# Edge passes of a graph network: gathers that take their indices in place, masks loaded behind the scan, two stores in flight

## The diff under test

Pool's gathers read their indices from the columns of `index` in SBUF, with fixed addresses and no loop, and wait only until PE has turned the group that had the same set. ACT reads the weights from `WE` in place. SP loads a mask for group g+6 once the scan of group g is done, in a step of its own ahead of the store. Stores have one semaphore for each of the two output buffers, and SP waits for the landing of store g after it has issued store g+1.

```diff
--- before.py
+++ after.py
@@ -204,7 +204,6 @@
         place_hi, place_lo, pay_hi, pay_lo, oh_place, oh_pay, no_places, digit_tmp = carve(
             YBASE, *[((ET,), F32)] * 4, ((2, GT, ET), BF16), ((2, GT, 2, P), BF16), ((P + ET,), BF16), ((3, ET), I32))
         idxbuf = sb("idxbuf", [P, SETS, GT], I32)
-        wbuf = sb("wbuf", [P, SETS, GT])
         maskbuf = sb("maskbuf", [P, SETS, GT * P], BF16)
         ident = sb("ident", [P, P])
         iota_p = sb("iota_p", [P, 1])
@@ -1167,9 +1166,10 @@
             op0, op1 = ops
             with Stage(nc, name) as st:
                 got = gathered
-                ready = [st.sem(f"ready{q}") for q in range(SETS)]
-                names = ("scaled", "turned", "scanned", "back", "pairs", "o_free", "stored", "go_pool", "go_act", "go_sp")
-                scaled, turned, scanned, back, pairs, o_free, stored, go_pool, go_act, go_sp = (st.sem(n) for n in names)
+                mask_in = [st.sem(f"mask_in{q}") for q in range(SETS)]
+                stored = [st.sem(f"stored{b}") for b in range(2)]
+                names = ("scaled", "turned", "scanned", "back", "pairs", "o_free")
+                scaled, turned, scanned, back, pairs, o_free = (st.sem(n) for n in names)
                 fm = st.stack.enter_context(nc.psum_tensor(f"{name}_fm", [P, 2, 2, GT * P], F32))
                 em = st.stack.enter_context(nc.psum_tensor(f"{name}_em", [P, 2, 2, D], F32))
                 side = beside(st, name)
@@ -1179,45 +1179,38 @@
                     return side[engine](eng) if engine in side else ([], [])
 
                 out_rows = PR[0:EP, :].rearrange("(t p) d -> p t d", p=P)
-                uses = 3 if weighted else 2
                 block = st.block()
 
                 @block.sync
                 def _(eng):
-                    def prefetch(g, q):
-
-                        eng.dma_start(idxbuf[:, q, :], index[:, ds(g * GT, GT)]).then_inc(ready[q], 16)
-                        eng.dma_start(maskbuf[:, q, :], mask[0:1, ds(g * (GT * P), GT * P)].broadcast_to([P, GT * P])).then_inc(ready[q], 16)
-                        if weighted:
-                            eng.dma_start(wbuf[:, q, :], WE[:, ds(g * GT, GT)]).then_inc(ready[q], 16)
+                    def prefetch(g, q, turn):
+                        eng.wait_ge(scanned, g - SETS + 3)
+                        eng.dma_start(maskbuf[:, q, :], mask[0:1, ds(g * (GT * P), GT * P)].broadcast_to([P, GT * P])).then_inc(mask_in[q], 16)
+
+                    def store(g, q, turn):
+                        eng.wait_ge(pairs, g * 2 + 6)
+                        eng.dma_start(out_rows[:, ds(g * GT, GT), :], O[:, q % 2, :, 0:D]).then_inc(stored[q % 2], 16)
+
+                    def landed(g, q, turn):
+                        eng.wait_ge(stored[q % 2], turn * (SETS // 2 * 16) + (q // 2 * 16 + 16))
+                        eng.sem_inc(o_free, 1)
 
                     for q in range(SETS):
-                        prefetch(q, q)
-
-                    def store(g, q):
-                        eng.wait_ge(pairs, g * 2 + 6)
-                        eng.sem_inc(go_sp, 1)
-                        eng.dma_start(out_rows[:, ds(g * GT, GT), :], O[:, q % 2, :, 0:D]).then_inc(stored, 16)
-                        if not isinstance(g, int) or g + SETS < NG:
-                            prefetch(g + SETS, q)
-                        eng.wait_ge(stored, g * 16 + 16)
-                        eng.sem_inc(o_free, 1)
-
+                        eng.dma_start(maskbuf[:, q, :], mask[0:1, q * (GT * P):(q + 1) * (GT * P)].broadcast_to([P, GT * P])).then_inc(mask_in[q], 16)
                     early, late = beside_on("sync", eng)
-                    pipelined(NG, SETS, eng, *early, (lambda g, q, turn: store(g, q), 0), *late, flat=flat)
-                    if "sync_end" in side:
-                        side["sync_end"](eng)
+                    pipelined(NG, SETS, eng, *early, (lambda g, q, turn: None if isinstance(g, int) and g < SETS else prefetch(g, q, turn), SETS),
+                              (store, 1), (landed, 0), *late, flat=flat)
 
                 @block.gpsimd
                 def _(eng):
-                    def gather(g, q, turn):
-                        eng.wait_ge(ready[q], turn * (16 * uses) + 16 * uses)
-                        eng.sem_inc(go_pool, 1)
+                    for g in range(NG):
+                        q = g % SETS
+                        if g >= SETS:
+                            eng.wait_ge(turned, g - SETS + 1)
                         for k in range(GT):
+                            t = g * GT + k
                             eng.indirect_dma_start(G[:, q * GT + k, 0:D], None, T,
-                                                   bass.IndirectOffsetOnAxis(ap=idxbuf[:, q, k:k + 1], axis=0)).then_inc(got[q].sem, 16)
-
-                    pipelined(NG, SETS, eng, (gather, 0))
+                                                   bass.IndirectOffsetOnAxis(ap=index[:, t:t + 1], axis=0)).then_inc(got[q].sem, 16)
 
                 @block.tensor
                 def _(eng):
@@ -1255,6 +1248,7 @@
                     eng.sem_inc(scanned, 1)
 
                     def scan(g, q, turn):
+                        eng.wait_ge(mask_in[q], turn * 16 + 16)
                         eng.wait_ge(turned, g + 1)
                         eng.wait_ge(pairs, g * 2 + 2)
                         eng.wait_ge(scanned, g + 2)
@@ -1276,7 +1270,8 @@
                     def scale(g, q, turn):
                         got[q].arrived(eng, turn * GT + GT)
                         for k in range(GT):
-                            last = eng.activation(G[:, q * GT + k, 0:D], G[:, q * GT + k, 0:D], ACT.Copy, scale=wbuf[:, q, k:k + 1])
+                            last = eng.activation(G[:, q * GT + k, 0:D], G[:, q * GT + k, 0:D], ACT.Copy,
+                                                  scale=WE[:, ds(g * GT + k, 1)])
                         last.then_inc(scaled, 1)
 
                     def evac(g, q, turn):
```

## What the kernel has to compute

```python
# network 0, three layers: rows scaled by the weight of the edge, summed by dst
m = f[src] * edge_w[:, None, None]
agg = jax.ops.segment_sum(m, dst, num_segments=n)
# network 1: theta(x_dst - x_src) + phi(x_src), relu, maximum by dst
out = jax.ops.segment_max(e, dst, num_segments=x.shape[0])
# network 3, three layers: the same, maximum by src
agg = jax.ops.segment_max(e, src, num_segments=N)
```

## Baseline

| | |
|---|---|
| time, median of 3 runs (lowest to highest) | 6918.08 us (6905.06 to 6921.12) |
| the profiled execution: its time, its span | 6923.75 us, 6921.8 us |
| mean granted clock of TensorE | 0.68 |
| PE busy | 3574.0 us (52%) |
| DVE busy | 3350.5 us (48%) |
| POOL busy | 3304.1 us (48%) |
| ACT busy | 1790.9 us (26%) |
| moved by DMA | 1039.33 MB, mean 150 GB/s |

### Profiler output for the unedited kernel

The page is one execution under the profiler, slowest core; times in us unless marked ns, Lnnn a source line. Parts: engine busy times, 40 slices in busy tenths (PEclk is TensorE's granted clock), DMA queues, the critical chain, the costliest instruction groups (busy, mean ns, idle before and its releaser), DMA issues. The chain is left out here.

```text
span 6921.8 us, 77457 instructions
## 1 busy us (share of the span) xinstructions
PE 3574.0 (52%) x17780; PEld 2926.9 (42%) x17780; DVE 3350.5 (48%) x7592; ACT 1790.9 (26%) x4041; POOL 3304.1 (48%) x3472
## 2 busy tenths in 40 slices
PE   5565555555555555655445552544454444644443
PEld 5554445554554443443323332443444344433342
DVE  6765444453554446666546666333343333433334
ACT  3444334442443331111222221211111111111111
POOL 4555355553555425544355553355534555245552
PEclk7666767777776777777666675656576666766665
DMA  4666456662665515555357773455534555245552
GB/s 121 189 184 190 119 160 176 173 179 90 178 178 164 161 43 147 161 150 148 105 145 204 204 211 88 124 161 163 164 100 133 164 169 164 85 140 164 166 164 77
DMA packets 968371, 1039.33 MB, mean 150 GB/s; under 512 B 303391, under 2 KB 846877, under 8 KB 968261
## 3 DMA queue, kind: packets, MB, share of 16 engines
q1 hardware_dynamic: 805076, 595.16, 29.3%
q0 software_dynamic: 163184, 442.91, 23.4%
HBM read 586.09 MB, written 449.35 MB: 150 GB/s over the span
## 5 line engine op out<-in xcount | busy, mean ns | idle before, releaser
L1217 POOL DMA_INDIRECT WORK<-table,idxbuf x2744 | 2598.8, 947 | 2785.5 <-DMA maskbuf<-low_src 929.2
L1262 DVE TENSOR_TENSOR_SCAN WORK<-maskbuf,WORK,e_fm 128x512 f32<-128x512 bf16 x1372 | 1679.0, 1265 | 1659.9 <-ACT WORK L1286 1270.5
L1232 PE MATMUL e_fm<-ident,WORK 128*128 128x128 f32 x5488 | 1149.2, 378 | 1665.0 <-DVE WORK L1262 648.1
L1232 PEld LDWEIGHTS e_fm<-ident,WORK 128*128 128x128 f32 x5488 | 948.4, 200 | 1823.4 <-issue 1269.8
L1286 ACT ACTIVATE WORK<-e_em 128x512 f32<-128x512 f32 x1372 | 784.2, 594 | 3256.3 <-remote 1468.9
L1241 PE MATMUL e_em<-ident,WORK 128*128 128x128 f32 x5488 | 1115.7, 367 | 812.6 <-ACT WORK L1286 481.2
L1241 PEld LDWEIGHTS e_em<-ident,WORK 128*128 128x128 f32 x5488 | 956.9, 197 | 886.3 <-ACT WORK L1286 487.8
L1279 ACT ACTIVATE WORK<-WORK,wbuf 128x256 f32<-128x256 f32 x1176 | 500.0, 498 | 482.7 <-DMA WORK<-table,idxbuf 443.2
L1614 POOL DMA_INDIRECT WORK<-table_attention,idxbuf x392 | 377.5, 963 | 291.2 <-DMA ARENA<-attention_masks 157.9
L854 DVE SCALAR_TENSOR_TENSOR ARENA<-e_rb,upto 128x128 bf16<-128x128 f32 x392 | 90.6, 287 | 695.7 <-remote 382.7
L1644 PE MATMUL att_o<-WORK 128*128 128x264 f32 x784 | 314.1, 569 | 0.0
(11 more groups left out here) (309 smaller groups left out, 4210.6 us busy)
## 6 DMA issues: line engine op xcount, KB each, us to landing
edge_results<-WORK SPq DMA_DIRECT2D x686, 512.0 KB
edge_results_attention<-WORK SPq DMA_DIRECT2D x98, 544.0 KB
WORK<-table,idxbuf POOLq DMA_INDIRECT x2744
maskbuf<-nst_dst SPq DMA_DIRECT2D x294, 128.0 KB
maskbuf<-low_src SPq DMA_DIRECT2D x294, 128.0 KB
ARENA<-dst_row SPq DMA_DIRECT2D x98, 256.0 KB
table<-ARENA SPq DMA_DIRECT2D x35, 640.0 KB, 3.2
maskbuf<-low_dst SPq DMA_DIRECT2D x98, 128.0 KB
```

Source lines behind the costliest of these rows:

```text
L1217: eng.indirect_dma_start(G[:, q * GT + k, 0:D], None, T, bass.IndirectOffsetOnAxis(ap=idxbuf[:, q, k:k + 1], axis=0)).then_inc(got[q].sem, 16)
L1232: last = eng.transpose(fm[:, q % 2, h, k * P:(k + 1) * P], G[:, q * GT + k, h * P:(h + 1) * P], ident[:, :])
L1262: last = eng.tensor_tensor_scan(S[:, q % 2, h, :], maskbuf[:, q, :], fm[:, q % 2, h, :], S[:, 1 - q % 2, h, GT * P - 1:GT * P], op0, op1)
```

## Timing with the edit

Faster: a run takes 2.7% less time than it did.

| | before | after |
|---|---|---|
| time, median (lowest to highest) | 6914.26 us (6905.06 to 6921.12) | 6725.73 us (6715.7 to 6732.08) |
| span of the profiled execution | 6921.8 us | 6726.6 us |
| ratio, with its 95% interval | | 0.9727 [0.9709, 0.9745] |

The kernel is faster by 188.5 us, 2.7%. The forecast was 6250 us, 668 us less than the 6918 us before; the measured time lies inside the stated range of 5700 to 6850 us, but with less than a third of the gain. Pool no longer waits for loads in the passes (1939.6 us of it before), but it waits for something else now. The waits of the kernel after, whole span: us in total, times, longest us.

What follows compares the result with a forecast made beforehand. Pool was taken to bound the passes: 5.0 us a group against 7.0, at most 1372 us over 686 groups. Half of it, about 670 us, off the 6918 us before gave 6250 us, range 5700 to 6850.

Steps and rivals of the forecast that it cites:

- held up by loads which it did not need to wait for: Pool in the passes: waits 1939.6 us over the kernel for mask, index and weight loads; the change removes that wait.
- Pool's own 5.0 us: Pool's floor for a group of four gathers, one issued every 1.25 us, against 7.0 us a group before.
- gathers with fixed index columns come no faster: Pool's issue pace in the passes: a gather by a fixed index column also comes every 1.25 us.
- The step that failed: Pool's gain over 686 groups: at most 2.0 us each, 1372 us; half of it expected, about 670 us saved.
- carry other work in order on DVE: The three weighted passes: side work on DVE, one reason to expect only half of the 1372 us.
- Pool is the busiest engine in the passes: In the passes: Pool is the busiest single engine and also the one held up, idle until a mask has landed.
- the second store in flight and the shorter list on SP: SP's queue: 686 index and 294 weight loads taken off, store g+1 may start before store g lands; no separate size.
- The other side: Pool's steady issuing or crowded DMA engines: 7.1 us or more a group, about 6980 us; chance of slower 0.07.

## Review

### Why the prediction was wrong

**What held.** The prediction said that Pool was held up by loads which it did not need to wait for, and that without this wait a group of four gathers in a plain pass comes nearer to Pool's own 5.0 us. The last three passes fell from 695 to 706 us to between 577 and 580 us, 5.9 us a group, somewhat over half of the way from 7.1 to 5.0 us. It also said that gathers with fixed index columns come no faster; they are still 1.25 us apart.

**The step that failed** is the term of the sum: about half of the gap between 7.0 us and Pool's own 5.0 us, so 1 us a group, for all 686 groups, put at 670 us in all. It took the seven passes for one case. Five of them gained 549 us. The two weighted passes with the ranking of edges beside them went from 705.9 and 710.8 us to 895.8 and 896.7 us, 1.9 us a group longer, and gave back 376 us. The sentence of the prediction on these passes, that they "carry other work in order on DVE", was there as a reason to halve the gain, with no price. The prediction's opening statement, that Pool is the busiest engine in the passes, holds by busy time for the plain ones (363.8 us against PE's 324.9 us in the fifth pass) and not for the ranking ones (362.4 us against PE's 397.5 us in the second); with the 0.30 us between two gathers counted in (1.25 us for each of 392, 490 us), Pool is ahead in both. The prediction priced a group from rows of a plain pass alone.

**The main cause of the measured outcome** is a closed loop in those two passes, which the changed wait on Pool sets up. Released by PE's turning of two groups close together, Pool issues eight gathers in a row. PE's products for the ranking, asked for some 3 us into that stretch, reach DVE only 1.9 us after its last gather, 6.3 us behind their recorded end in the turn that was read line by line (over the passes 4.9 us and more); once Pool has no gather left, DVE takes them 0.04 us behind it. DVE takes them ahead of a scan, PE turns the next group behind the scan, and Pool waits for that turning: 18.25 us for two groups, 9.1 us a group, with Pool idle for 8.6 us of it. Two kernels, each with the loop cut at a different link, show it. With Pool held in these passes until ACT had copied out the group that used the same buffers, they took 668.4 and 669.9 us and the kernel 6267.8 us. With Pool left alone and DVE taking the ranking products behind the scan, they took 657.9 and 656.6 us and the kernel 6261.68 us. Either cut is worth about 460 us of the kernel's time, more than twice what the whole change gained. Without the loop the prediction of 6250 us would nearly have been met, though that agreement is partly luck: the passes that gained did so by 110 us each in the mean (58 to 129) and not by 98, and the two ranking passes, with the loop cut, gained only 37 to 54 us.

**The parts of the change.** The prediction counted the second store in flight and the shorter list on SP among the reasons for the gain. With one store in flight and the mask loaded behind it, as before, the kernel took 6728.81 us against 6725.73 us, and every pass kept its length within 4 us: beside Pool's new wait, the second store and the other place of the mask load did nothing that shows. What counts most is Pool's wait: when Pool also waited for the mask of its group, now loaded behind a scan, the plain passes went back to between 645 and 659 us, the ranking passes to 693.0 and 712.5 us, and the kernel took 6688.32 us. That undoes 54 to 63% of the gain in the plain passes. Whether the rest comes from the index loads that are gone or from the earlier mask load stays open; no run brought the index and weight loads back.

**The other side.** The prediction named, as the strongest way to a slower kernel, that Pool's steady issuing holds the other engines back; it had a row of it from before the change, ACT's second copy of a group 5.75 us behind the first with PE's record complete. That is the effect that decided. It was spread over all passes or none, when the question was in which of them an engine that waits for PE stands, in order, ahead of what lets Pool go on. In the plain passes results come late too, but these passes still run at 5.9 us a group, against Pool's own 5.0 us. The timeline of one of them after:

```profile
5543.55 0.94 POOL L1212 DMA_INDIRECT WORK<-table,BYSRC  x1 [2.82 <-remote]
...
5548.24 1.04 PE L1234 MATMUL e_em<-ident,WORK 128*128 128x128 f32 x8
...
5556.48 0.60 ACT L1281 ACTIVATE WORK<-e_em 128x512 f32<-128x512 f32 x1 [9.26 <-remote]
5557.13 1.12 PE L1234 MATMUL e_em<-ident,WORK 128*128 128x128 f32 x4 [6.19 <-ACT WORK L1281]
5557.29 0.95 POOL L1212 DMA_INDIRECT WORK<-table,BYSRC  x1 [0.30 <-issue]
5559.32 0.60 ACT L1281 ACTIVATE WORK<-e_em 128x512 f32<-128x512 f32 x1 [2.25 <-PE e_em L1234]
...
5561.07 0.94 POOL L1212 DMA_INDIRECT WORK<-table,BYSRC  x1 [2.83 <-remote]
```

PE's turning back of both halves of a group is recorded as done at 5549.28; PE's signals for them are recorded at 5556.45 and 5559.30 and ACT's copies start at 5556.48 and 5559.32, while Pool issues without a pause from 5543.55 to 5558.24. Pool then stands idle for 2.83 us, and 17.52 us go to three groups, 5.8 us each; without that idle time they would take 4.9 us each. That the late results are all that keeps the plain passes from 5.0 us is argued from such rows; no run took the lateness away.

**What stays open** is why results of PE come late while Pool issues gathers. With gathers of 64 instead of 256 columns and with gathers of 64 instead of 128 rows the ranking passes took 896.3 and 898.1 us, the plain ones 579.6 and 581.9 us: it is neither the bytes nor the rows, and the DMA engines were at 0.35 of their time in one of these passes. Whether PE's work itself or only the news of it is slow wasn't told apart. The rows above have a hint, and no more, that it is the news: PE's next transposes have their recorded start at 5557.13, right behind ACT's copy, while the signal of older ones comes at 5559.30. The Trainium skill (SBUF — State Buffer, the section on its two separate sides) says that among the engines only VectorE and GpSimd contend for a port, and that PE and ACT wait for nobody there. No run here tests it; DVE's scans took 1.26 us each before and after; by that page the cause would lie elsewhere than in reads and writes of that memory.

### What to carry to other kernels

An engine that is let run ahead doesn't only fill its own gaps: ask which results come late while it runs, and whether the engine that waits for them, in the order of its own program, stands ahead of what releases the first engine. Where it does, the two close a loop whose turn is the sum of all its links; put the late result behind the work that others wait for, or release the runner at another point. And sum a change by stage when the stages carry different side work: one wait here was worth -129 us in one pass and +190 us in another.

### What the runs showed of the hardware

- While Pool issued eight indirect gathers back to back, DVE, which waited for the ranking matmuls of pass 2, started 4.9 to 6.5 us behind their recorded end and 1.8 to 2.0 us behind the last gather of the stretch, the first turn apart. Early in a stretch it was on time, 0.04 us behind the recorded end and 2.2 us into the stretch (with Pool held back in these passes), and so it was once Pool had no gather left, again 0.04 us.
- An indirect gather costs Pool nearly the same whatever it brings: 949 ns for 128 rows of 1 KB, 950 ns for 128 rows of 256 bytes, 914 ns for 64 rows of 1 KB, and each time 0.30 us until the next.
- Reading 128 indices straight from a column of a wide tile costs Pool no more than from a small buffer: 949 ns against 947 ns in the mean.
